# Cross attention in units of 8 heads over two row tiles, with the exponentials split between ScalarE's two sources

**Profile.** One profiled execution on the slowest core, in us unless ns is written; L12 is line 12 of the kernel. 1 busy time (PEld: TensorE's weight loads), 2 busy tenths in 40 slices (PEclk: granted clock), 3 DMA queues, 4 the chain that ended last, 5 costly groups with the idle time before them and its releaser, 6 DMA issues. The chain is left out here.

```text
span 3554.5 us, 50775 instructions
## 1 busy us (share of the span) xinstructions
PE 2562.0 (72%) x17568; PEld 1843.1 (52%) x17568; DVE 2111.9 (59%) x4825; ACT 1193.3 (34%) x3275; POOL 692.2 (19%) x725
## 2 busy tenths in 40 slices
PE   5776899999983666509999990233333999999972
PEld 3554555555552444309899890132222666666641
DVE  5776788888884555620000004799986555555559
ACT  1221445545541333202222220344442443443320
POOL 1000222332222222160000006211220111111112
PEclk9998999999996777759999995556566999999995
DMA  2000000000004000041121114000001000000001
GB/s 62 1 0 18 26 23 22 22 22 25 26 10 159 11 12 10 11 139 32 55 84 60 55 55 123 8 0 1 1 0 42 18 18 17 17 18 19 19 7 42
DMA packets 106469, 114.68 MB, mean 32 GB/s; under 512 B 26721, under 2 KB 97181, under 8 KB 105060
## 3 DMA queue, kind: packets, MB, share of 16 engines
q1 hardware_dynamic: 100580, 100.17, 9.6%
q0 software_dynamic: 5760, 12.87, 1.2%
HBM read 78.07 MB, written 36.76 MB: 32 GB/s over the span
## 5 line engine op out<-in xcount | busy, mean ns | idle before, releaser
L1464 DVE COPY ex_y<-ex_ps_y 112x512 f32<-112x512 f32 x40 | 27.6, 691 | 564.6 <-PE ex_ps_y L1431 564.6
L779 PE MATMUL ca_scores<-ca_qm,ca_kT 128*125 128x448 f32 x768 | 318.3, 550 | 15.0 <-DVE ca_es L708 15.0
L1431 PE MATMUL ex_ps_y<-moe_w,ex_hT 128*112 128x256 f32 x1280 | 282.9, 379 | 0.0
L1421 PE MATMUL ex_ps_h<-ex_xT,moe_w 128*128 128x224 f32 x1280 | 251.8, 355 | 1.1 <-ACT ex_xT L1445 1.1
L1431 PEld LDWEIGHTS ex_ps_y<-moe_w,ex_hT 128*112 128x112 f32 x1280 | 223.3, 177 | 46.8
L1421 PEld LDWEIGHTS ex_ps_h<-ex_xT,moe_w 128*128 128x128 f32 x1280 | 244.6, 192 | 4.6 <-ACT ex_xT L1445 1.5
L705 DVE TENSOR_REDUCE ca_mx<-ca_scores 125x8 f32<-125x896 f32 x192 | 207.9, 1083 | 32.2 <-PE ca_scores L779 30.5
L1453 ACT ACTIVATE ex_hT<-ex_ps_h 128x448 f32<-128x448 f32 x160 | 86.9, 543 | 408.8 <-PE ex_ps_h L1421 408.8
L1865 PE MATMUL gr_ps_q<-ident_bf,gr_qb 112*128 112x112 bf16 x64 | 8.9, 294 | 293.6 <-DVE gr_qb L1764 293.6
L708 DVE TENSOR_TENSOR ca_es<-ca_scores,ca_mx 125x896 f32<-125x896 f32 x192 | 209.5, 1091 | 6.6
L779 PEld LDWEIGHTS ca_scores<-ca_qm,ca_kT 128*125 128x125 f32 x768 | 136.1, 187 | 147.2 <-issue 138.3
(11 more groups left out here) (442 smaller groups left out, 5895.7 us busy)
## 6 DMA issues: line engine op xcount, KB each, us to landing
moe_w<-L_ffn_moe_w SPq DMA_DIRECT2D x16, 1024.0 KB
ca_ct<-ctx SPq DMA_DIRECT2D x32, 375.0 KB
lc_ct<-ctx SPq DMA_DIRECT2D x32, 375.0 KB
expert_in<-ma_zeros SPq DMA_DIRECT2D x7, 1280.0 KB
ex_xr<-expert_in SPq DMA_DIRECT2D x40, 224.0 KB
expert_out<-ex_y SPq DMA_DIRECT2D x40, 224.0 KB
rows_a_x<-x SPq DMA_DIRECT2D x8, 448.0 KB
x<-rows_a_x SPq DMA_DIRECT2D x32, 112.0 KB
```

What stands on the lines that cost most here:

```text
L779: last = nc.tensor.matmul(ps_s[0:TN, 2 * i + h, 0:W4], kT[:, p, i, t * TN:(t + 1) * TN], qm[:, p, i, 4 * h:4 * h + 4].rearrange("p h n -> ...
L1421: last = nc.tensor.matmul(ps_h[h][:, j * R2:(j + 1) * R2], w1s[:, p // PER, i, f * P:(f + 1) * P], xT[:, p % 2, i], start=i == 0, stop=i = ...
L1431: last = nc.tensor.matmul(ps_y[p % 2][0:S, b * D:(b + 1) * D], hT[:, p % 2, f, b * S:(b + 1) * S], w2s[:, p // PER, f], start=f == 0, stop ...
```

**Timings so far.**

- median time of 3 runs: 3557.05 us
- the profiled execution: 3556.23 us, span 3554.5 us
- score products, first to last: 370.5 to 1054.0 us of the span
- TensorE busy, whole span: 2562.0 us (72%)
- VectorE busy, whole span: 2111.9 us (59%)
- ScalarE busy, whole span: 1193.3 us (34%)
- granted TensorE clock, whole span: 0.855
- granted TensorE clock, 800 to 900 us: 1.00

**Computes.**

```python
def _L0_xattn_ref(queries, keys, values, Wq, bq, Wk, bk, Wv, bv, Wo, bo):
    import jax, jax.numpy as jnp
    import numpy as np
    import math
    D_MODEL = 256
    N_HEADS = 16
    D_HEAD = D_MODEL // N_HEADS
    N, L, _ = queries.shape
    S = keys.shape[1]
    H, D = (N_HEADS, D_HEAD)
    q = (queries @ Wq + bq).reshape(N, L, H, D)
    k = (keys @ Wk + bk).reshape(N, S, H, D)
    v = (values @ Wv + bv).reshape(N, S, H, D)
    sm = jnp.einsum('nlhd,nshd->nlhs', q, k) / math.sqrt(D)
    sm = jax.nn.softmax(sm, axis=1)
    attn = jnp.einsum('nlhs,nshd->nlhd', sm, v).reshape(N, L, H * D)
    return attn @ Wo + bo
...
x = x + _L0_xattn_ref(_layernorm(x, axis=-1), ctx_1024, ctx_1024, L0_xattn_Wq, L0_xattn_bq, L0_xattn_Wk, L0_xattn_bk, L0_xattn_Wv, L0_xattn_bv, L0_xattn_Wo, L0_xattn_bo)
```

**Change tried.**

- A unit is one chunk t and one half i (8 heads, two banks); the stages of scores, maxima and exponentials are per unit instead of per chunk.
- A score product contracts over 64 channels (4 heads) instead of 128: the lower half of the array's rows writes one bank of the unit, the upper half the other. The mask of the queries is half as wide (HB = 4).
- VectorE takes the negated maximum of all 8 heads, and shifts only the first 4 into SBUF. ScalarE exponentiates the last 4 straight from the bank, head by head, with the maximum as its bias and the sum from its accumulator; then the shifted 4 in one instruction, which VectorE sums. The scale of the scores moves into the queries.
- A unit's banks are free again when both the shift and the direct exponentials are done.
- Normalizing x moves from VectorE to GpSimd; projection, key copies and values are split into parts with semaphores of their own, and the order of the stages on each engine is new.
- The loop is written out over all 32 batches, so that indices are constants.

```diff
+        self.link(self.nc.gpsimd.tensor_tensor(c["head16_half"][:], c["head16"][:, 0:4], c["head16"][:, 4:8], ALU.add))
...
+    HB = HC // 2
...
-        qm = sb("qm", [P, 2, DC, HC, S])
...
-            def shifted(t):
-                def fn(k, p):
-
-                    for i in range(DC):
-                        scores = ps_s[0:TN, 2 * i:2 * i + 2, 0:W4].rearrange("t b (h n) -> t b h n", h=4)
-                        top = mx[:, t, HC * i:HC * (i + 1)].rearrange("t (b h) -> t b h", b=2)
-                        dve.wait_ge(s_done[i], TC * n(k, p) + t + 1)
-                        nc.vector.tensor_reduce(top, scores, AX.X, ALU.max).then_inc(max_done[i], 1)
-                        dve.wait_ge(max_done[i], TC * n(k, p) + t + 1)
-                        after(k, p, dve, av_done[t])
-                        nc.vector.tensor_tensor(es[:, t, i * HC * S:(i + 1) * HC * S].rearrange("t (b h n) -> t b h n", b=2, h=4),
-                                                scores, top.unsqueeze(3).to_broadcast([TN, 2, 4, S]),
-                                                ALU.subtract).then_inc(sub_done[i], 1)
...
+            def shifted(t, i):
+                def fn(_, b):
+                    scores = ps_s[0:TN, 2 * i:2 * i + 2, 0:W4].rearrange("t b (h n) -> t b h n", h=4)
+                    top = mx[:, t, HC * i:HC * (i + 1)].rearrange("t (b h) -> t b h", b=2)
+                    dve.wait_ge(s_done[i], unit(b, t))
+                    after(b, dve, av_done[t])
+                    V.tensor_reduce(top, scores, AX.X, ALU.max, negate=True).then_inc(max_done[i], 1)
+                    dve.wait_ge(max_done[i], unit(b, t))
+                    V.tensor_tensor(es[:, t, i * HC * S:i * HC * S + W4].rearrange("t (h n) -> t h n", h=4), scores[:, 0],
+                                    top[:, 0].unsqueeze(2).to_broadcast([TN, 4, S]), ALU.add).then_inc(sub_done[i], 1)
                 return fn
...
             def summed(t):
-                def fn(k, p):
+                def fn(_, b):
                     ch.begin()
-                    dve.wait_ge(exp_done[t], n(k, p) + 1)
-                    after(k, p, dve, vn_done[t])
-                    if t < TC - 1:
-                        ch.link(nc.vector.tensor_reduce(rs[:, t], es[:, t].rearrange("t (h n) -> t h n", h=H), AX.X, ALU.add))
-                        nc.vector.reciprocal(rs[:, t], rs[:, t]).then_inc(sum_done[t], 1)
-                    else:
-                        nc.vector.reciprocal(rs[:, t], es_sum[:]).then_inc(sum_done[t], 1)
+                    dve.wait_ge(exp_done[t], DC * (b + 1))
+                    heads = es[:, t].rearrange("t (i h n) -> t i h n", i=DC, h=HC)[:, :, 0:4]
+                    after(b, dve, vn_done[t])
+                    ch.link(V.tensor_reduce(es_sum[:, t].rearrange("t (i h) -> t i h", i=DC)[:, :, 0:4], heads, AX.X, ALU.add))
+                    V.reciprocal(rs[:, t], es_sum[:, t]).then_inc(sum_done[t], 1)
                 return fn
...
-            pipeline(dve, NB, [(shifted(0), 2), (summed(2), 3), (shifted(1), 2), (summed(0), 2), (values, 1), (norm, 0),
-                               (summed(1), 2), (residual, 3), (shifted(2), 2)])
...
+            pipeline(dve, NB, [(shifted(0, 0), 2), (shifted(0, 1), 2), (summed(2), 3), (shifted(1, 0), 2), (summed(0), 2),
+                               (shifted(1, 1), 2), (shifted(2, 0), 2), (summed(1), 2), (residual, 3), (values01, 1),
+                               (shifted(2, 1), 2), (values2, 1)], NB)
...
-            def scores(t):
-                def fn(k, p):
+                last.then_inc(v2_done, 1)
+
+            def scores(t, i):
+                def fn(_, b):
                     if t == 0:
-                        pe.wait_ge(kT_done, n(k, p) + 1)
-                    for i in range(DC):
-                        if t == 0:
-                            pe.wait_ge(qm_done, DC * n(k, p) + i + 1)
-                        if t > 0 or not (isinstance(k, int) and n(k, p) == 0):
-                            pe.wait_ge(sub_done[i], TC * n(k, p) + t)
-                        for h in range(2):
-                            last = nc.tensor.matmul(ps_s[0:TN, 2 * i + h, 0:W4], kT[:, p, i, t * TN:(t + 1) * TN],
-                                                    qm[:, p, i, 4 * h:4 * h + 4].rearrange("p h n -> p (h n)"),
-                                                    start=True, stop=True)
-                        last.then_inc(s_done[i], 1)
+                        pe.wait_ge(kc_done[i], b + 1)
+                        pe.wait_ge(qm_done, DC * b + i + 1)
+                    if unit(b, t) > 1:
+                        pe.wait_ge(sub_done[i], unit(b, t) - 1)
+                        pe.wait_ge(direct_done[i], unit(b, t) - 1)
+                    for h in range(2):
+                        r = slice(64 * h, 64 * (h + 1))
+                        last = nc.tensor.matmul(ps_s[0:TN, 2 * i + h, 0:W4], kT[r, b % 2, i, t * TN:(t + 1) * TN],
+                                                qm[r, b % 2, i].rearrange("p h n -> p (h n)"), start=True, stop=True)
+                    last.then_inc(s_done[i], 1)
                 return fn
...
-            pipeline(pe, NB, [(scores(0), 2), (transposed, 1), (weighted(1), 3), (scores(1), 2), (project, 1),
-                              (weighted(2), 3), (output, 3), (scores(2), 2), (weighted(0), 2)])
+            pipeline(pe, NB, [(scores(0, 0), 2), (weighted(1), 3), (scores(0, 1), 2), (transposed, 1), (scores(1, 0), 2),
+                              (weighted(2), 3), (project(0), 1), (scores(1, 1), 2), (project(1), 1), (output, 3),
+                              (scores(2, 0), 2), (values01, 1), (weighted(0), 2), (scores(2, 1), 2), (values2, 1)], NB)
...
-            def exps(t):
-                def fn(k, p):
-                    for i in range(DC):
-                        half = es[:, t, i * HC * S:(i + 1) * HC * S]
-                        act.wait_ge(sub_done[i], TC * n(k, p) + t + 1)
-                        if t < TC - 1:
-                            last = nc.scalar.activation(half, half, ACT.Exp, scale=DH ** -0.5)
-                            continue
-                        if i == 0:
-                            after(k, p, act, sum_done[t])
-                        for h in range(HC * i, HC * (i + 1)):
-                            head = es[:, t, h * S:(h + 1) * S]
-                            last = nc.scalar.activation(head, head, ACT.Exp, scale=DH ** -0.5, accum_out=es_sum[:, h:h + 1])
-                    last.then_inc(exp_done[t], 1)
+            A(bq[:], bias["q"][:], ACT.Copy, scale=DH ** -0.5).then_inc(bq_done, 1)
+            act.wait_ge(bq_done, 1)
+
+            def exps(t, i):
+                def fn(_, b):
+                    act.wait_ge(max_done[i], unit(b, t))
+                    after(b, act, av_done[t])
+                    for h in range(HC * i + 4, HC * (i + 1)):
+                        last = A(es[:, t, h * S:(h + 1) * S], ps_s[0:TN, h // 4, (h % 4) * S:(h % 4 + 1) * S],
+                                 ACT.Exp, bias=mx[:, t, h:h + 1], accum_out=es_sum[:, t, h:h + 1])
+                    last.then_inc(direct_done[i], 1)
+                    act.wait_ge(sub_done[i], unit(b, t))
+                    part = es[:, t, i * HC * S:i * HC * S + W4]
+                    A(part, part, ACT.Exp).then_inc(exp_done[t], 1)
                 return fn
...
-            pipeline(act, NB, [(exps(0), 2), (copy_t, 1), (copy_kq, 1), (exps(1), 2), (copy_a, 3), (exps(2), 2)])
...
+            pipeline(act, NB, [(exps(0, 0), 2), (exps(0, 1), 2), (copy_t, 1), (exps(1, 0), 2), (copy_a, 3), (copy_kq(0), 1),
+                               (exps(1, 1), 2), (copy_kq(1), 1), (exps(2, 0), 2), (exps(2, 1), 2)], NB)
...
+            def norm(_, b):
+                after(b, g, t_done)
+                G.tensor_scalar(xn[:], rows.batch(b), m.mv[:, b, 0:1], m.rs[:, b:b + 1], ALU.subtract, ALU.mult).then_inc(xn_done, 1)
...
+            def mask_q(_, b):
                 for i in range(DC):
-                    nc.gpsimd.tensor_tensor(qm[:, p, i], qb[:, i].unsqueeze(1).to_broadcast([P, HC, S]),
-                                            c["head16"][:].unsqueeze(2).to_broadcast([P, HC, S]),
-                                            ALU.mult).then_inc(qm_done, 1)
-
-            def biased(k, p):
-
-                g.wait_ge(xn_done, n(k, p) + 1)
-                nc.gpsimd.tensor_tensor(rows.batch(n(k, p)), rows.batch(n(k, p)), bo[:], ALU.add).then_inc(xb_done, 1)
+                    g.wait_ge(qb_done[i], b + 1)
+                    after(b, g, s_done[i], TC, 2)
+                    G.tensor_tensor(qm[:, b % 2, i], qb[:, i].unsqueeze(1).to_broadcast([P, HB, S]),
+                                    c["head16_half"][:].unsqueeze(2).to_broadcast([P, HB, S]), ALU.mult).then_inc(qm_done, 1)
...
-            pipeline(g, NB, [(normalized(2), 3), (normalized(0), 2), (mask_q, 1), (biased, 2), (normalized(1), 2)])
```

(95 more changed lines are left out.)

70 lines of the change are left out of this document (32 added, 38 removed).

**Forecast.** TensorE was taken to bound the stage, before and after. Its work of about 16.7 us plus switching and waiting made 17.6 us a batch, 4.0 × 32 = 128 us saved: 3430 us, 8 times in 10 between 3385 and 3495.

**Effect.**

| | before | after |
|---|---|---|
| median time | 3558.79 us (5 runs) | 3543.72 us (5 runs) |
| lowest to highest | 3556.93 to 3563.46 us | 3539.94 to 3548.34 us |
| profiled execution, span | 3554.5 us | 3542.0 us |
| PE busy, whole span | 2562.0 us | 2472.6 us |
| DVE busy, whole span | 2111.9 us | 1983.1 us |

A forecast was written before the change was run, and what follows sets the result against it.

The forecast's parts named there:

- TensorE sets the pace before, VectorE close behind.: Decoder stage before the change: of 100 us TensorE is busy 96, VectorE 88.6 and ScalarE 50.9; a batch takes 21.59 us.
- Row tiles overlap, scores fall from 9 us to about 5 a batch, and TensorE's work to about 16.7.: Score products on TensorE: two halves run at once, taking TensorE from 20.7 us a batch to 16.7, plus some layout switching.
- VectorE falls to about 15 us a batch, ScalarE rises to 12.5.: VectorE from 19.1 us by narrower subtractions, cheaper sums and normalization on GpSimd; ScalarE from about 11 by more exponentials.
- Neither then exceeds TensorE, but the bank is free only after maximum and exponentials, so some waiting stays. I take 17.6 us a batch.: Batch length: TensorE still sets the pace, with some waiting for banks; 17.6 us a batch saves 128 us over 32 batches.
- Writing out changes little: Loop over the batches written out: little effect, as each engine's instructions stay nearly as many.
- The strongest way to the other side: Score products: row tiles do not overlap, scores keep 9 us, switching adds about 1 us a batch: 3589 us; slower 0.10.

**Why the prediction was wrong.**

The main cause, shown: the work went down nearly as forecast, but the order of the stages on the engines, each of which runs its stages in a fixed order, turned the gain into waits. Of a batch's 20.84 us TensorE is busy 17.3, waits 2.05 for the values of one chunk and 1.49 for the residual. The same instructions in another order took 3411.6 us, 132 us less than the change as it was made (3543.7) and 4.2% less than the kernel before.

- *TensorE sets the pace before, VectorE close behind.* Right. The prediction read 96 of 100 us for TensorE and 88.6 for VectorE.
- *Row tiles overlap, scores fall from 9 us to about 5 a batch, and TensorE's work to about 16.7.* Right in kind. A unit of scores (8 heads of one chunk, six units a batch) went from 1.55 to 0.95 us of TensorE's time, 9.3 to 5.7 us a batch, and TensorE's work to 17.3 us. (The 24 score products that the prediction counts are the 24 instructions of 12 products; its sum is not touched by that.) In the order that leaves no waits, taking the row tiles back cost 94 us (3505.6). The Trainium skill (TensorEngine Tiling (Array Packing), Theoretical Speedup) gives up to 2 times for contractions of 64 rows or fewer; here the unit gained 1.55 / 0.95 = 1.6.
- *VectorE falls to about 15 us a batch, ScalarE rises to 12.5.* VectorE came to 15.0. ScalarE came to 14.2: a single-head exponential straight from the bank, with bias and sum, took 353 ns where the prediction had taken over 281 from one that read SBUF. It did not set the pace.
- *"Neither then exceeds TensorE, but the bank is free only after maximum and exponentials, so some waiting stays. I take 17.6 us a batch."* This step failed. From TensorE's work of 16.7 us it went to the length of a batch with 0.9 us for all waiting and for changes of layout, looked for the waiting at the banks, and never laid the new queues beside one another. The waits measured 3.5 us, and neither was for a bank. One is at the weighted sums of chunk 2, which stand on TensorE ahead of the projection and the next scores and need values that GpSimd makes from VectorE's late sums; VectorE then runs out of scores and waits 1.9 us for those that stand behind. The other is for the residual, which stands on VectorE behind maxima that wait for scores and behind sums. With the residual on VectorE and one copy on ScalarE moved ahead, these weighted sums moved later and nothing else changed, a batch took 17.48 us and the kernel 3426.1 us, close to the 17.6 and the 3430 that were forecast. In that order the forecast would have come true, in part by luck: its work was 0.6 us too low and its waiting too high.
- *The clock.* The prediction had no term for it. Behind the wait of 2.05 us TensorE was granted 1.2 GHz in place of 2.4 for 3.41 us in every fifth batch, and such a batch took 1.65 us longer. Filling the wait with products that nobody reads took 9.6 us off the change. With the residual alone moved ahead, the drops came in three batches of four: the move gave 22 us, and 50 with the wait filled on both sides of the comparison.
- *Writing out changes little.* Right: alone it gave 0.18% [0.09, 0.28] on the kernel before.
- *The strongest way to the other side* was row tiles that do not overlap. That did not happen; the loss came through the queues, which the prediction named only as "some waiting".

The parts depend on one another. Row tiles alone on the kernel before gave 0.41%, about as much as the whole change: VectorE was 89.9% busy, TensorE waited for its subtraction, and most of VectorE's idle time was a wait for TensorE's values. In the good order with VectorE shifting all eight heads, VectorE was 98.5% busy and the kernel took 3525.1 us. The Trainium skill (TensorEngine Tiling (Array Packing), PSUM Bottleneck) says that tiling speeds up TensorE but not the emptying of PSUM, the memory of the banks, and advises using both ScalarE and VectorE for it; these two runs agree, though VectorE's time here also holds sums that it reads from SBUF.

Moving one stage on one engine can give nothing: with the weighted sums of chunk 2 put later on TensorE alone, the kernel took 3544.7 us, since the projection behind them then waited 2.1 us for ScalarE's copy. With that copy moved ahead as well it took 3475.6.

Not settled: how much the row tiles alone would give on the kernel before in another order, which no run tried; why the drops of the clock came more often once the residual was moved; and whether an order exists that beats 16.89 us a batch, where TensorE shows no idle time.

**What to carry to other kernels.**

When a change cuts the busy time of the engine that sets the pace, the next limit can be the order of the queues. Write the stages of each engine beside one another and ask, at every wait, whether what the other side is waiting for stands behind it in the same queue. Be ready to move a stage on more than one engine, since moving one can merely rename the wait. In a profile the sign is that two engines each have idle time and name one another as releasers; and a wait on TensorE can cost more than its length, by the clock behind it.

**What was not expected of the hardware.**

- Behind a wait of 2.05 us a batch came stretches of 3.41 us at 1.2 GHz: in one batch of five, and in three of four with the residual moved ahead. With only the wait of 1.49 us left (19.05 us a batch) none came. A single long wait is not needed, though: with row tiles alone on the kernel before they came, seven times, behind two waits of about 1 and 1.2 us with 1.0 us of products between them.
- Products that nobody reads made the kernel faster, by 38 us in one case and by 9.6 in another.
- Normalizing 112x256 took 1.22 us on GpSimd where VectorE had taken 0.52 (medians over all batches), and an exponential of 125x112 took 353 ns from the bank with bias and sum, 281 from SBUF with the sum alone.
